# A graph network's residual projection computed one stage later, on rows loaded again

**Profile.** How to read it: one execution, slowest core, us unless ns; L and a number is a source line. 1 busy time by engine, 2 the same in 40 slices (tenths; PEclk the granted TensorE clock), 3 DMA queues, 4 the chain that set the end, 5 groups by cost and what they waited for, 6 DMA issues and landing times. The chain is left out here.

```text
span 5278.8 us, 87667 instructions
## 1 busy us (share of the span) xinstructions
PE 3764.9 (71%) x19735; PEld 3034.6 (57%) x19735; DVE 3535.5 (67%) x11639; ACT 2254.4 (43%) x6184; POOL 3877.5 (73%) x3935
## 2 busy tenths in 40 slices
PE   6888767767776887699987776566666656555775
PEld 5666566654554555455556664466666655555665
DVE  5555566654444888688876665666666656666999
ACT  1111177763443666555546665222222211112887
POOL 7766377767776777677767775777777757775999
PEclk7666698989998999999999998555555556777998
DMA  5555355656665677645446797233333235666665
GB/s 122 134 125 127 102 147 155 154 138 198 196 195 186 196 202 199 168 123 133 133 127 202 210 202 159 59 68 67 68 68 69 69 88 156 156 155 134 191 193 163
DMA packets 473389, 757.67 MB, mean 144 GB/s; under 512 B 140994, under 2 KB 215886, under 8 KB 473234
## 3 DMA queue, kind: packets, MB, share of 16 engines
q1 hardware_dynamic: 351570, 519.68, 30.7%
q0 software_dynamic: 119168, 235.45, 23.7%
q10 hardware_dynamic: 2496, 0.89, 0.1%
HBM read 467.93 MB, written 287.71 MB: 143 GB/s over the span
## 5 line engine op out<-in xcount | busy, mean ns | idle before, releaser
L135 POOL DMA_INDIRECT n_agg<-tmp_agg,all_last_idx x784 | 763.9, 974 | 328.0 <-issue 235.6
L135 POOL DMA_INDIRECT e_src<-tmp_x,all_src_idx x784 | 775.5, 989 | 286.8 <-issue 237.5
L135 POOL DMA_INDIRECT e_src<-in_x,all_src_idx x392 | 392.9, 1002 | 170.1 <-issue 110.6
L135 POOL DMA_INDIRECT n_agg<-tmp_att,all_last_idx x392 | 392.6, 1002 | 149.4 <-issue 119.2
L135 POOL DMA_INDIRECT n_peak<-tmp_peak,all_last_idx x392 | 388.8, 992 | 135.5 <-issue 104.2
L135 POOL DMA_INDIRECT e_src<-tmp_table,all_src_idx x392 | 370.1, 944 | 158.1 <-issue 119.1
L482 ACT ACTIVATE n_out<-n_y,n_shift,n_rs 128x128 f32<-128x128 f32 x1176 | 480.8, 482 | 1.0 <-DVE n_shift L1079 0.8
L135 POOL DMA_INDIRECT e_dst<-tmp_a_dst,all_dst_idx x392 | 392.1, 1000 | 119.4 <-issue 119.4
L1631 PE MATMUL e_ps_h<-all_ident,e_src 128*128 128x128 f32 x392 | 106.8, 428 | 411.5 <-issue 336.1
L1820 PE MATMUL n_ps_t<-all_ident,n_part 128*128 128x128 f32 x784 | 223.0, 379 | 230.1 <-DVE n_part L1779 229.8
L1167 PE MATMUL e_ps_y<-e_basis,e_xT 128*128 128x512 f32 x784 | 355.0, 596 | 0.0
(11 more groups left out here) (287 smaller groups left out, 12222.7 us busy)
## 6 DMA issues: line engine op xcount, KB each, us to landing
tmp_x<-n_out SPq DMA_DIRECT2D x294, 256.0 KB
tmp_agg<-e_out SPq DMA_DIRECT2D x196, 256.0 KB
tmp_peak<-e_out SPq DMA_DIRECT2D x98, 512.0 KB
n_x<-tmp_x SPq DMA_DIRECT2D x196, 256.0 KB
tmp_table<-n_tab SPq DMA_DIRECT2D x98, 272.0 KB
tmp_att<-e_out SPq DMA_DIRECT2D x98, 272.0 KB
n_own<-tmp_table SPq DMA_DIRECT2D x98, 272.0 KB
e_keep<-tmp_keep SPq DMA_DIRECT2D x196, 128.0 KB
```

The costliest lines, as they stand in the source:

```text
L135: pool.indirect_dma_start(out[:, k * width:(k + 1) * width], None, table, bass.IndirectOffsetOnAxis(ap=index[:, k:k + 1], axis=0)).then_in ...
```

**Timings so far.**

| | before |
|---|---|
| median of 3 runs | 5286.78 us (5281.38 to 5294.68) |
| profiled execution | 5280.48 us, span 5278.8 us |
| busy TensorE / VectorE / ScalarE / GpSimd | 71% / 67% / 43% / 73% |
| moved by DMA | 757.67 MB, mean 144 GB/s |
| residual projection, first and last start | 2781.6 and 3280.1 us |
| node attention's products, first and last start | 4329.7 and 4840.2 us |

**Task.**

```python
x = _layernorm(x + _L2_gnn_ref(...))            # x3
# fourth layer, on x3:
h = (x @ W).reshape(n, H, C)                    # H = 4, C = 32
alpha = leaky_relu((h * att_src).sum(-1)[src] + (h * att_dst).sum(-1)[dst])
out = segment_sum(h[src] * segment_softmax(alpha, dst)[..., None], dst).reshape(n, 128) + bias
out = _ln(_bn(out, bn_gamma, bn_beta), ln_gamma, ln_beta)
identity = _bn(x @ res_W + res_b, bnres_gamma, bnres_beta)   # _bn: mean and variance over all nodes
x = _layernorm(x + relu(out + identity))
```

**Change tried.** The projection and its statistics leave `node_relations`, with their two PSUM banks, their semaphores and the load of `res_w`. `node_attention` gets them: SyncE loads each chunk of `x3` (256 KB, eight buffers), TensorE turns it in four 128x128 blocks, ScalarE copies the turned chunk out of PSUM, TensorE multiplies it by `res_w`, and VectorE takes the statistics two chunks late. `res_w` is loaded there before TensorE starts.

```diff
@@ node_relations
-            pe.wait_ge(s_w, 80)
+            pe.wait_ge(s_w, 64)
...
-            def project(c, q, u):
-                pe.wait_ge(s_yT, c + 1)
-                if reused(c, 2):
-                    pe.wait_ge(s_rst, c - 1)
-                pe.matmul(ps_r[u % 2][:, :], S["res_w"][:, :], oT[:, u % 4, :], start=True, stop=True).then_inc(s_res, 1)
-
-            run_chunks(pe, (turn, 0), (multiply, 1), (turn_out, 7), (table, 8), (project, 9))
+            run_chunks(pe, (turn, 0), (multiply, 1), (turn_out, 7), (table, 8))
...
-            act.dma_start(S["res_w"][:, :], D["L3_gnn_res_W"]).then_inc(s_w, 16)
...
                     act.wait_ge(s_tab, 2 * (c - 3))
-                    act.wait_ge(s_res, c - 3)
...
-            def statistics(c, q, u):
-                dve.wait_ge(s_res, c + 1)
...
-                dve.bn_stats(S["res_stats"][:, bass.ds(c * 6, 6)], seen).then_inc(s_rst, 1)
-
             run_chunks(dve, (inverse, 5), (residual, 2), (shifts, 5), (row_statistics, 3), (relu_add, 2),
-                       (moments, 3), (statistics, 10))
+                       (moments, 3))
@@ node_attention
+        x = r.sb("x", [P, SLOTS, CH])
+        xT = r.sb("xT", [P, 2, CH])
+        ps_x = [r.ps(f"x{i}") for i in range(2)]
+        ps_r = [r.ps(f"r{i}") for i in range(2)]
...
+            def load_x(c, q, u):
+                if reused(c, SLOTS):
+                    sp.wait_ge(s_turned, c - SLOTS + 1)
+                sp.nop(nofuse=True)
+                sp.dma_start(x[:, u, :], rows(D["x3"], c)).then_inc(s_x[u], 16)
+
-            run_chunks(sp, (load_own, 0), (store, 6))
+            run_chunks(sp, (load_own, 0), (load_x, 0), (store, 6))
...
-            run_chunks(dve, (exponents, 0), (weigh, 1), (statistics, 3))
+            def projected(c, q, u):
+                dve.wait_ge(s_res, c + 1)
+                short = isinstance(c, int) and c == NCH - 1
+                bank = ps_r[u % 2][:, :]
+                seen = bank.rearrange("f (k p) -> f k p", k=K)[:, :, 0:LAST // K] if short else bank
+                dve.nop(nofuse=True)
+                dve.bn_stats(S["res_stats"][:, bass.ds(c * 6, 6)], seen).then_inc(s_rst, 1)
+
+            run_chunks(dve, (exponents, 0), (weigh, 1), (statistics, 3), (projected, 2))
...
+            act.dma_start(S["res_w"][:, :], D["L3_gnn_res_W"]).then_inc(s_resw, 16)
...
+            def copy(c, q, u):
+                act.wait_ge(s_turned, c + 1)
+                if reused(c, 2):
+                    act.wait_ge(s_res, c - 1)
+                act.activation(xT[:, u % 2, :], ps_x[u % 2][:, :], ACT.Copy).then_inc(s_T, 1)
+
-            run_chunks(act, (exponentials, 0), (leave, 2))
+            run_chunks(act, (exponentials, 0), (copy, 0), (leave, 2))
...
-            run_chunks(pe, (add, 1))
+            def turn(c, q, u):
+                pe.wait_ge(s_x[u], 16 * (q + 1))
+                if reused(c, 2):
+                    pe.wait_ge(s_T, c - 1)
+                for k in range(K):
+                    ins = pe.transpose(ps_x[u % 2][:, k * P:(k + 1) * P], x[:, u, k * F:(k + 1) * F], S["ident"][:, :])
+                ins.then_inc(s_turned, 1)
+
+            def project(c, q, u):
+                pe.wait_ge(s_T, c + 1)
+                if reused(c, 2):
+                    pe.wait_ge(s_rst, c - 1)
+                pe.matmul(ps_r[u % 2][:, :], S["res_w"][:, :], xT[:, u % 2, :], start=True, stop=True).then_inc(s_res, 1)
+
+            pe.wait_ge(s_resw, 16)
+            run_chunks(pe, (turn, 0), (project, 1), (add, 1))
```

More of the change, by code:

```diff
@@ L1279, in node_relations @@
         ps_h = [r.ps(f"h{i}") for i in range(2)]
-        ps_r = [r.ps(f"r{i}") for i in range(2)]
         s_w = r.sem("w")
@@ L1307, in node_relations @@
         s_tabbed = r.sem("tabbed")
-        s_res = r.sem("res")
-        s_rst = r.sem("rst")
         ctx.callback(r.close)
@@ L1411, in _ @@
             act.activation(wT[:, :], ps_h[0][:, 0:P], ACT.Copy).then_inc(s_wT, 1)
-            act.wait_ge(s_w, 80)
+            act.wait_ge(s_w, 64)
             act.activation(wcat[:, 0:F], w[:, :], ACT.Copy).then_inc(s_wcat, 1)
@@ L1456, in _ @@
         def _(dve):
-            dve.wait_ge(s_w, 80)
+            dve.wait_ge(s_w, 64)
             for j in range(2):
@@ L1694, in node_attention @@
         out = r.sb("out", [P, SLOTS, CH])
+        x = r.sb("x", [P, SLOTS, CH])
+        xT = r.sb("xT", [P, 2, CH])
         ps_t = [r.ps(f"t{i}") for i in range(2)]
+        ps_x = [r.ps(f"x{i}") for i in range(2)]
+        ps_r = [r.ps(f"r{i}") for i in range(2)]
         s_bias = r.sem("bias")
+        s_x = r.sems("x")
+        s_turned = r.sem("turned")
+        s_T = r.sem("T")
+        s_res = r.sem("res")
+        s_rst = r.sem("rst")
         s_agg = r.sems("agg")
@@ L1706, in node_attention @@
         s_mm = r.sem("mm")
+        s_resw = r.sem("resw")
         s_out = r.sem("out")
```

**Estimate beforehand.** GpSimd's gather issue, 5.1 us a chunk, was taken to pace both stages. From 5286.8 us, 3 us less and 3 us more of drain and a few microseconds for later gathers gave 5290 us, range 5277 to 5310 us.

**Effect.** The edit hardly moved the run time (+0.35%).

The kernel after takes 5301.86 us (median of 7 runs, 5292.03 to 5311.06), the kernel before in the same comparison 5281.47 us (median of 7). The ratio is 1.0035, with a 95% interval of 1.0022 to 1.0048: slower by about 18 us (by the medians 20 us), clear of noise. The time lies inside the range that was forecast, 12 us above its likeliest case.

What follows compares the result with a forecast made beforehand.

Steps and rivals of the forecast that it cites:

- its likeliest case: Whole kernel: a time of 5290 us, within a range of 5277 to 5310 us.
- No change had been called likeliest: Whole kernel: no change had a chance of 0.66, against 0.13 for faster and 0.21 for slower.
- the sum: Whole kernel: 5286.8 us - 3 + 3, and a few microseconds for later gathers, making 5290 us.
- its upper end: Whole kernel: 5310 us, should DMA slow gather issue in the last third of node attention; slower had chance 0.21.
- the 20 us behind that end: Last third of node attention: its 170 us grow by about 20 if issues fall from 39 to 35 in 50 us.
- GpSimd's issue of gathers paces both stages: Node relations and node attention: four gathers a chunk, 1.28 us each, 5.1 us a chunk, set the pace.
- 2 to 4 us of drain: Node relations, behind its last gather: the drain may shorten by 2 to 4 us; the 500 us for 98 chunks stay.
- the moved work fits into node attention between the gathers: Node attention: VectorE's added 0.67 us fits in its waits; TensorE reaches 4.5 of 5.1 us a chunk.
- TensorE was over-priced: Node attention: TensorE's 2.8 us a chunk, plus 1.1 for projection and about 0.65 for the turn, comes to 4.5 us.
- the load brings the DMA share to 0.85: Node attention: the load adds some 50 GB/s to 154, for an estimated DMA share of 0.85.
- the drain of node attention may grow by 2 to 4 us: End of node attention: the drain may grow by 2 to 4 us.
- the strongest way to a slower end is DMA: Last third of node attention: fewer gathers issued at a full DMA share, about 20 us more, to 5310 us.

**Why the forecast was right in its range, and what it under-priced.**

The change made the kernel slower by 0.35% (0.22% to 0.48%; medians 5281.5 and 5301.9 us). The range of 5277 to 5310 us held. No change had been called likeliest (0.66); a loss of 0.35%, clear of noise, is more than that, though small. That the miss looks small is partly luck: the sum added some 3 us to a time before of 5286.8 us, and the change cost about 18 us on 5281.5 us, so a base 5 us too high hid a third of the error. What made the range wide enough is its upper end, and the 20 us behind that end were misread, as told below. The main cause, shown from both sides: the added loads of `x3`, 256 KB a chunk, meet gathers that grow dearer along node attention, and the DMA queues fill. With the loads alone added to the old kernel it became slower by 0.36% (0.24% to 0.48%), as much as by the whole change; with everything but the loads it stayed where it was, at a ratio of 1.0000 (0.9988 to 1.0011).

- That GpSimd's issue of gathers paces both stages, 5.1 us a chunk: right. Node attention's 392 gathers span 510.8 us before and 512.4 us after, 5.2 us a chunk.
- That taking the projection out of node relations gains nothing but 2 to 4 us of drain: right that the stage does not get shorter by the work taken out, 1.8 us a chunk on two engines. With the removal alone the kernel took 0.9998 of its old time (0.9987 to 1.0008), so even the 3 us of drain cannot be shown.
- That the moved work fits into node attention between the gathers: right. With the work but not the loads the stage took 530.2 us, against 529.4 us before. TensorE was over-priced, at 4.5 us a chunk: it is busy 35.54 of 50 us after (4650 to 4700 us), some 3.6 us a chunk. The added projection and turn cost 1.13 and 0.70 us a chunk, close to the 1.1 and 0.65 us reckoned; what became cheaper is the work that was there before. Its matmuls took 360 to 380 ns each before and 310 to 319 ns after, while the granted clock of that window rose from 0.75 to 0.92.
- That the load brings the DMA share to 0.85, which would do no harm, since node relations still issued 39 gathers in 50 us at 0.98: this step failed. The share was reckoned from bytes, at the price of the window 4650 to 4700 us, where it came to 0.89. But in the kernel before the same 4.2 MB of gathers already takes 24% of the queues early in the stage and 54% late, so with the load the share reached 0.96 from 4750 to 4800 us and 0.99 from 4800 to 4825 us. And an undisturbed rate of issue was read as no loss. GpSimd runs up to eight chunks ahead, and it kept its pace while the consumer fell behind.
- That the drain of node attention may grow by 2 to 4 us: this is the term that was mis-sized. It grew by 14.9 us, from 18.6 to 33.5 us. VectorE waited up to 6.6 us for table rows at the end and started its last chunk 20.9 us after the last gather instead of 5.5 us.
- That the strongest way to a slower end is DMA, with about 20 us more because GpSimd issues fewer gathers: the right resource, but the size agrees by luck. GpSimd's rate stayed, and the drain grew; only with the loads alone was GpSimd held up, by 8.1 us. The 20 us were read from a window, 3200 to 3250 us of the kernel before, in which node relations issues 35 gathers in place of 39. In that window the gathers simply end: the last starts at 3243.6 us, and until then they leave every 1.28 us as elsewhere. That row shows no slower issue.

The line of the kernel before that gives the end of these gathers (it counts an earlier stage's too):

```profile
L135 POOL DMA_INDIRECT n_agg<-tmp_agg,all_last_idx x784: 940/945/1507, 633.2 to 3243.6; - x196
```

That the gathers grow dear by the row numbers that they read is shown too. With row numbers from the first 16 chunks throughout, the late gathers' share fell from 57.6% to 25.9%, node attention took 526.1 us, and the kernel with all the change's loads and work took 0.9994 of the time before (0.9981 to 1.0007). The likeliest reason, not shown by itself, is that nodes without edges all read one row: by the inputs they are 16% of the nodes in the first 16 chunks and 59% late in the stage.

**What to carry to other kernels.**

A producer that runs several buffers ahead keeps its pace while its consumers fall behind, until the buffers are used up; look at the lag between its last item and theirs, for the loss comes out in the drain. Before adding traffic to a stage, read the DMA share and the GB/s at the stage's worst moment, not at its mean: a share that rises at constant GB/s says that the packets have become dearer. Work that moved between two stages which another engine paces gained nothing here where it left, and cost what its new transfers cost where it arrived.

**What the runs showed of the hardware.**

- Gathers of the same bytes and packets can cost more than twice as much DMA time by the rows that they read: in the kernel before 23.6% of the queues at 4360 to 4440 us and 53.7% at 4720 to 4800 us (1939 and 1954 packets); in the changed kernel late 57.6%, and 25.9% with the row numbers of the first 16 chunks. Late, most gathers read one common row; that this is the reason is likely and not shown by itself.
- When the queues are full (a share of 0.99 at 4800 to 4825 us), SyncE's issue itself takes long: 4 to 7 us for transfers that issue in 0.33 us elsewhere in the same stage, and each holds up the issues behind it: the one that starts at 4827.87 us takes 7.00 us, and the next starts at 4834.96 us.
- TensorE's granted clock was higher where the same stage gave it more to do. In node attention, 4650 to 4700 us, it was 0.75 before (146 matmuls), 0.92 with the added turn and projection (212) and 0.66 with the loads alone (144), which lies within the 0.65 to 0.77 of the windows of this stage before; in node relations, 2850 to 2900 us, 0.97 before (253) and 0.90 without the projection (237). These are means between the two levels, 0.50 (1.2 GHz) and 1.00 (2.4 GHz). The Trainium skill says in "TensorE: Matmul & The Clock Gate", Part 1, that the default state is throttled and activity releases it; these windows agree in direction. The busy share alone does not tell: in edge attention, 3500 to 3550 us of the kernel before, TensorE was busy 31.09 of 50 us at a clock of 0.50.
